# The end of a state-space and mixture-of-experts layer rebuilt: output projection in parts

**Profile.** How to read it: one execution, slowest core, us unless ns; L and a number is a source line. 1 busy time by engine, 2 the same in 40 slices (tenths; PEclk the granted TensorE clock), 3 DMA queues, 4 the chain that set the end, 5 groups by cost and what they waited for, 6 DMA issues and landing times. The chain is left out here.

```text
span 1066.6 us, 19357 instructions
## 1 busy us (share of the span) xinstructions
PE 748.2 (70%) x6824; PEld 472.5 (44%) x6824; DVE 926.4 (87%) x842; ACT 562.2 (53%) x847; POOL 577.3 (54%) x391
## 2 busy tenths in 40 slices
PE   1768783024556989999899899989899985423336
PEld 1725352001223656566566566656566652111124
DVE  6579976799999989999999999989899989999963
ACT  0204054543234867787787878878778773112200
POOL 5001147777405566666575676656667566777710
PEclk9689896555555989999999999999999996555558
DMA  9993004783224999999999999999999996333332
GB/s 333 352 341 102 0 31 162 247 283 116 72 53 117 254 280 282 271 289 304 270 288 294 294 281 303 292 261 303 293 284 299 274 294 187 100 101 101 100 111 81
DMA packets 190399, 232.01 MB, mean 218 GB/s; under 512 B 51169, under 2 KB 146786, under 8 KB 190050
## 3 DMA queue, kind: packets, MB, share of 16 engines
q1 hardware_dynamic: 181090, 205.61, 67.7%
q0 software_dynamic: 9216, 25.18, 7.5%
HBM read 153.52 MB, written 77.07 MB: 216 GB/s over the span
## 5 line engine op out<-in xcount | busy, mean ns | idle before, releaser
L949 DVE TENSOR_TENSOR_SCAN H<-ps,U 128x1024 f32<-128x1024 f32 x256 | 582.4, 2285 | 37.5 <-ACT ps L674 33.1
L674 ACT ACTIVATE ps<-ps,Acur 128x1024 f32<-128x1024 f32 x256 | 279.1, 1090 | 236.0 <-PE ps L1113 234.5
L577 POOL TENSOR_TENSOR U<-X,B 128x1024 f32<-128x1024 f32 x100 | 237.2, 2372 | 233.8 <-DMA X<-g_d 160.0
L1113 PE MATMUL ps<-PK,sel 24*128 24x512 bf16 x824 | 158.7, 445 | 208.3 <-DVE H L949 131.8
L1102 PE MATMUL ps<-H,CB 128*32 128x128 f32 x4096 | 240.9, 395 | 5.7 <-DVE H L949 5.7
L1113 PEld LDWEIGHTS ps<-PK,sel 24*128 24x128 bf16 x824 | 43.8, 93 | 315.9 <-issue 279.2
L1102 PEld LDWEIGHTS ps<-H,CB 128*32 128x32 f32 x4096 | 143.7, 130 | 85.4 <-issue 25.6
L577 POOL TENSOR_TENSOR U<-GS,B 128x1024 f32<-128x1024 f32 x50 | 119.6, 2392 | 15.9 <-DVE H L949 11.9
L608 POOL DMA_INDIRECT WE<-yg_d,slot x96 | 93.9, 978 | 39.9 <-issue 22.1
L563 POOL DMA_INDIRECT xg_d<-XN,slot x96 | 98.8, 1029 | 30.0 <-issue 28.8
L1171 PE MATMUL ps<-XT,WE 128*128 128x128 f32 x720 | 102.2, 287 | 16.3 <-DMA WE<-w_exp_dram 16.3
(11 more groups left out here) (146 smaller groups left out, 643.4 us busy)
## 6 DMA issues: line engine op xcount, KB each, us to landing
X<-g_d SPq DMA_DIRECT2D x200, 256.0 KB, 6.2
WE<-w_exp_dram SPq DMA_DIRECT2D x182, 256.0 KB, 4.9
xg_d<-CB SPq DMA_DIRECT2D x23, 1024.0 KB, 11.0
XG<-xg_d SPq DMA_DIRECT2D x92, 256.0 KB, 6.0
yg_d<-YO SPq DMA_DIRECT2D x90, 256.0 KB, 6.2
PK<-pk_d SPq DMA_DIRECT2D x64, 128.0 KB, 5.6
pk_d<-GS SPq DMA_DIRECT2D x16, 256.0 KB, 3.6
X<-x_dram SPq DMA_DIRECT2D x4, 512.0 KB, 5.9
```

The costliest lines, as they stand in the source:

```text
L577: nc.gpsimd.tensor_tensor(U[:, c % 4, :], rows, B2[:, b * L:(b + 1) * L], ALU.mult).then_inc(u_pool, 1)
L674: nc.scalar.activation(a_tile(c), a_tile(c), ACT.Exp, scale=Acur[:, b, pair:pair + 1]).then_inc(a_ready, 1)
L949: V.tensor_tensor_scan(H[:, (s // GRP % 2) * GRP + s % GRP, :], a_tile(s), U[:, s % 4, :], 0.0, ALU.mult, ALU.add).then_inc(scan_done, 1)
L1113: return mm(ps[:, bank, :], sel[32 * g:32 * g + ROWS, c % SUB, :], PK[32 * g:32 * g + ROWS, c // SUB % NPK, :], start=True, stop=True)
```

**Old kernel.**

| | us |
|---|---|
| median of the three timed runs | 1082.25 |
| the profiled execution's own time | 1068.33 |
| its span in the trace | 1066.6 |
| VectorE busy | 926.4 |
| TensorE busy | 748.2 |
| GpSimd busy | 577.3 |
| ScalarE busy | 562.2 |

**Task.**

```
xn  = layernorm(x)
# state space part, on xn
xn2   = layernorm(xn) * norm_w + norm_b
dt    = softplus(low-rank projection of xn2 + bias)          # per channel
h     = exp(dt * A) * h + dt * B * xn2                       # 256 channels x 64 states, in time
y     = sum over states of h * C                             # C repeats with period 64
ssm   = (y + xn * D_param) @ out_proj_w.T
# experts, on xn
shared = relu(xn @ w_up)^2 @ w_down                          # 512 wide
routed = weighted sum of 6 of 64 experts per token
out = x + ssm + shared + routed
```

**Patch.** D * xn is no longer added to y. Instead D times the output weights (`dwo`, two ScalarE operations) is made early, and each tile of the shared experts' down-projection gets two more products, xnT times `dwo`, in the same PSUM accumulation. `wo` gets its own place and is loaded at the start. y is read back from DRAM in five pieces into `X` (unused in the last block): at step 15 of the last block the first 128 channels and 96 of the others, at step 26 the last 32 channels of the first sequence, and behind the block the last two groups, 16 channels each. ScalarE turns them into the order of time, over `xnT` (`turn`): three operations within the last block, two of half the size at the very end. TensorE projects right behind the last `y_rows`: tiles 0 to 7 whole, the first 128 channels of tiles 8 to 14, then their second 128 channels, then tile 15, in PSUM banks 0 to 6 in turn. VectorE adds into `XN` in place and the stores go out from there. The waits for `z2_ready`, `s_yT` and the stores of `YO` go; `y_turned`, `s_y` and `dwo_ready` are new.

```diff
--- before.py
+++ after.py
@@ -133,7 +133,9 @@
                XG[:, 1, :, :].rearrange("p u d -> p (u d)")]
         shared_out = [RL[:, :, :].rearrange("p u t -> p (u t)"), AS[:, :, :].rearrange("p u t -> p (u t)")]
 
-        wo = GS[:, 0, 0:512].rearrange("p (k m) -> p k m", k=2)
+        wo = sb("wo", [P, 2, D])
+        dwo = sb("dwo", [P, 2, D])
+        yT = X[:, :, :].rearrange("p a d -> p (a d)").rearrange("p (h b t) -> p h b t", h=2, b=NBATCH)
 
         sc = U[:, 2, :]
         scb = U[:, 0, :]
@@ -215,7 +217,8 @@
         moe_sq = sem("moe_sq")
         moe_L2 = sem("moe_L2")
         moe_out = sem("moe_out")
-        z2_ready = sem("z2_ready")
+        dwo_ready = sem("dwo_ready")
+        y_turned = sem("y_turned")
         up_mm = sem("up_mm")
         up_relu = sem("up_relu")
         up_sq = sem("up_sq")
@@ -234,7 +237,7 @@
         s_ys = [sem(f"y_stored{b}") for b in range(2)]
         s_mx = [sem(f"moe_loaded{b}") for b in range(MBUF)]
         s_mo = [sem(f"moe_stored{b}") for b in range(MBUF)]
-        s_yT = sem("yT_loaded")
+        s_y = [sem(f"y_{k}_loaded") for k in ("first_half", "second_half", "last_block", "last_groups")]
         s_g = [sem(f"rows_gathered{b}") for b in range(RING)]
         s_os = [sem(f"out_stored{b}") for b in range(2)]
 
@@ -350,6 +353,7 @@
             sp.dma_start(Wproj, xprojT).then_inc(w_in, 16)
             sp.dma_start(Wdt, dtT).then_inc(w_in, 16)
             sp.dma_start(Aneg[:, 0:P], A_l).then_inc(w_in, 16)
+            sp.dma_start(wo[:, :, :], outT).then_inc(wend_in, 16)
             sp.dma_start(wup, w_up.rearrange("(k p) m -> p k m", p=P)).then_inc(wsh_in, 16)
             sp.dma_start(wdn, w_down.rearrange("(k p) m -> p k m", p=P)).then_inc(wsh_in, 16)
             sp.dma_start(bias_b, gbias.partition_broadcast(P)).then_inc(bias_in, 16)
@@ -466,6 +470,18 @@
                         if not (isinstance(F, int) and F < 0):
                             ps_, pblk = ((s - GRP), it) if s >= GRP else (s - GRP + SL, it - 1)
                             store_group(F, pblk, ps_)
+                    if it == BLK - 1 and s == 2 * GRP - 1:
+
+                        sp.wait_ge(u_pool, by_gpsimd(BLK, 0) + 2)
+                        for par in range(2):
+                            sp.wait_ge(s_ys[par], 32 * ((BLK - 1) * 2))
+                        sp.dma_start(yT[:, 0, :, :], ys_d[0:P, :, :]).then_inc(s_y[0], 16)
+                        sp.dma_start(yT[0:P - CH, 1, :, :], ys_d[P:D - CH, :, :]).then_inc(s_y[1], 16)
+                    if it == BLK - 1 and s == 26:
+
+                        for par in range(2):
+                            sp.wait_ge(s_ys[par], 32 * (BLK * 2 - 1))
+                        sp.dma_start(yT[P - CH:, 1, 0, :], ys_d[D - CH:D, 0, :]).then_inc(s_y[2], 16)
                     if moe and s % 2 == 1:
                         i = s // 2
                         m = (it - PRE) * MPI + i
@@ -492,22 +508,16 @@
 
             sp.dma_start(XN[:, :, :], xs_d.rearrange("(k p) d -> p k d", p=P)).then_inc(x_again, 16)
 
-            sp.wait_ge(u_pool, by_gpsimd(BLK, 0) + 2)
-            sp.dma_start(wo, outT).then_inc(wend_in, 16)
             body(BLK - 1, False)
 
-            sp.wait_ge(y_filled, BLK * 4 - 1)
-            for par in range(2):
-                sp.wait_ge(s_ys[par], 32 * ((BLK * 4 - par) // 2))
-            sp.dma_start(H[:, 4:6, :], ys_d[0:P, :, :]).then_inc(s_yT, 16)
+            sp.wait_ge(s_ys[0], 32 * (BLK * 2))
+            sp.dma_start(yT[P - CH:P - CH // 2, 1, 1, :], ys_d[D - CH:D - CH // 2, 1, :]).then_inc(s_y[3], 16)
             store_group(BLK * 4 - 1, BLK - 1, SL - GRP)
-            for par in range(2):
-                sp.wait_ge(s_ys[par], 32 * (BLK * 4 // 2))
-            sp.wait_ge(s_yT, 16)
-            sp.dma_start(H[:, 6:8, :], ys_d[P:2 * P, :, :]).then_inc(s_yT, 16)
+            sp.wait_ge(s_ys[1], 32 * (BLK * 2))
+            sp.dma_start(yT[P - CH // 2:, 1, 1, :], ys_d[D - CH // 2:D, 1, :]).then_inc(s_y[3], 16)
             for k in range(TT):
                 sp.wait_ge(out_ready, k + 1)
-                sp.dma_start(out[k * P:(k + 1) * P, :], YO[:, k % 2, 0, :]).then_inc(s_os[k % 2], 16)
+                sp.dma_start(out[k * P:(k + 1) * P, :], XN[:, k, :]).then_inc(s_os[k % 2], 16)
             for par in range(2):
                 sp.wait_ge(s_os[par], 16 * TT // 2)
             for par in range(MBUF):
@@ -631,6 +641,10 @@
                 n = JN["dpre", q]
                 act.wait_ge(job_done, n + 1)
                 nc.scalar.copy(dpre[:, 512 * q:512 * q + 512], ps[:, job_bank(n), :]).then_inc(act_evac, 1)
+            act.wait_ge(wend_in, 16)
+            for h in range(2):
+                nc.scalar.activation(dwo[:, h, :], wo[:, h, :], ACT.Copy, scale=vec[:, h, 3:4]).then_inc(dwo_ready, 1)
+
             def shared_steps(first, last):
 
                 for s in range(first, last):
@@ -672,6 +686,12 @@
                     act.wait_ge(s_acur[b], (it + c // SL + 1) * 16)
                 act.wait_ge(dt_bcast, it * SL + c + 1)
                 nc.scalar.activation(a_tile(c), a_tile(c), ACT.Exp, scale=Acur[:, b, pair:pair + 1]).then_inc(a_ready, 1)
+
+            def turn(h, b, first, last):
+
+                yv = yT[:, h, b, :].rearrange("p (r c) -> p c r", r=PERIOD)[:, first:last, :]
+                zv = xnT[:, h, b * L:(b + 1) * L].rearrange("p (c r) -> p c r", r=PERIOD)[:, first:last, :]
+                nc.scalar.copy(zv, yv).then_inc(y_turned, 1)
 
             def evac_group(F, par):
                 if isinstance(F, int) and F < 0:
@@ -705,6 +725,14 @@
                         nc.scalar.copy(GS[:, act_slot(c), 512 * k:512 * k + 512], ps[:, 5, :]).then_inc(g_copied, 1)
                     if moe and s == SL - 1:
                         outputs(it, m - 1, MPI - 1)
+                    if it == BLK - 1 and s in (20, 21):
+                        if s == 20:
+                            act.wait_ge(s_y[0], 16)
+                        turn(0, s - 20, 0, PERIOD // 4)
+                    if it == BLK - 1 and s == SL - 1:
+                        act.wait_ge(s_y[1], 16)
+                        act.wait_ge(s_y[2], 16)
+                        turn(1, 0, 0, PERIOD // 4)
                     if s % GRP == 5:
                         evac_group(it * 4 + s // GRP - 1, (s // GRP - 1) % 2)
 
@@ -722,6 +750,9 @@
                 body(it, True)
             body(BLK - 1, False)
             evac_group(BLK * 4 - 1, 1)
+            act.wait_ge(s_y[3], 32)
+            for c in (0, 8):
+                turn(1, 1, c, c + 8)
 
 
         @block.vector
@@ -982,21 +1013,10 @@
 
 
 
-            for h in range(2):
-                dve.wait_ge(s_yT, 16 * (h + 1))
-                for b in range(2):
-                    yv = H[:, 4 + 2 * h + b, :].rearrange("p (r c) -> p r c", r=PERIOD)
-                    xv = xnT[:, h, b * L:(b + 1) * L].rearrange("p (c r) -> p r c", r=PERIOD)
-                    zv = H[:, 2 * h + b, :].rearrange("p (c r) -> p r c", r=PERIOD)
-                    V.scalar_tensor_tensor(zv, xv, vec[:, h, 3:4], yv, ALU.mult, ALU.add).then_inc(z2_ready, 1)
             dve.wait_ge(comb, TT * TOPK)
             for t in range(TT):
                 dve.wait_ge(fin_mm, t + 1)
-                if t < 2:
-                    dve.wait_ge(s_mo[t % 2], 16 * (NPAIR // MBUF + 1))
-                else:
-                    dve.wait_ge(s_os[t % 2], 16 * (t // 2))
-                V.tensor_tensor(YO[:, t % 2, 0, :], ps[:, 2 + t % 4, 0:D], XN[:, t, :], ALU.add)\
+                V.tensor_tensor(XN[:, t, :], ps[:, t % 7, 0:D], XN[:, t, :], ALU.add)\
                     .then_inc(out_ready, 1)
 
 
@@ -1023,8 +1043,13 @@
                 else:
                     pe.wait_ge(up_sq, 4 * q + 4)
                     for k in range(4):
-                        ins = nc.tensor.matmul(o[:, 0:D], hid[k][:, (i - 4) * P:(i - 3) * P], wdn[:, k, :],
-                                               start=(k == 0), stop=(k == 3))
+                        nc.tensor.matmul(o[:, 0:D], hid[k][:, (i - 4) * P:(i - 3) * P], wdn[:, k, :],
+                                         start=(k == 0), stop=False)
+                    t = 4 * q + i - 4
+                    pe.wait_ge(dwo_ready, 2)
+                    for h in range(2):
+                        ins = nc.tensor.matmul(o[:, 0:D], xnT[:, h, t * P:(t + 1) * P], dwo[:, h, :],
+                                               start=False, stop=(h == 1))
                     ins.then_inc(sh_mm, 1)
 
             for n, (kind, q, _) in enumerate(JOBS):
@@ -1209,20 +1234,28 @@
             for it in range(PRE, BLK - 1):
                 body(it, True)
             body(BLK - 1, False)
+            def project(t, h):
+
+                return mm(ps[:, t % 7, 0:D], xnT[:, h, t * P:(t + 1) * P], wo[:, h, :], start=(h == 0), stop=(h == 1))
+
             y_rows(BLK * 4 - 1, SL - GRP, 0, 16)
-
-
             pe.wait_ge(g_used, 2 * by_vector(BLK, 0))
```

(24 more changed lines are left out.)

**After the run.** New time over old: 0.986, so faster.

Twelve runs of the changed kernel have a median of 1064.23 us, twelve of the kernel before 1076.1; the ratio is 0.986 (95% interval 0.982 to 0.990). So the change makes the kernel faster by 1.0 to 1.8%. Ratio and interval come from those runs of each kernel that lie within 1.5% of its fastest, which is why the ratio isn't the quotient of the two medians (0.989). The profiled execution took 1064.66 us with a span of 1062.9.

The account below looks back on a forecast made before the run. At the end TensorE was taken to idle 12 us, then be paced by output stores. 5.8 - 17.4 = -11.6 us, 1068.33 to 1056.7 profiled, carried to the timed median: 1070.6 us, 1.07% less; range 1058 to 1076.

Parts of the forecast that it names:

- TensorE straight into projecting, at the full clock: End: projection follows the last y group without a gap, 64 records at 0.216 us, 13.8 us, done at 1046.5.
- The last group's way is hidden: End: store, read-back and two ScalarE copies lie beside 46 records of projection, 2 to 3 us to spare.
- The end gives 17.4 us: End of the kernel: last sum starts at 1046.6 (to 1047.1) instead of 1063.96.
- The moves within the last block cost nothing: Last block: ScalarE copies, changed SyncE waits and the 1.8 MB read taken as 0; the read's bound 0 to 4 us.
- The preparing stage pays 5.8 us: Preparing stage: extra shared-expert products move the second exponential and all that follows by 5.1 to 6.6 us, at most 8.7.
- The sum carried over to the median: Whole kernel: -11.6 us against the profiled execution, carried to the median of three timed runs, 1070.6 us.
- rival A: Whole kernel: the change comes out as summed, -10.8 to -13 us, about 1069 to 1071.5; chance 0.48.
- C: Preparing stage: its cost is absorbed by a later wait, up to -17 us, 1065; chance 0.09.
- B: Same mechanisms, dearer: low clock through tiles 14 and 15, gathers held up or late last read; about 1074; chance 0.38.
- D: End: clock doesn't stay up, 64 records take 27.5 us, the end gives 3.7 us; 1084.4; chance 0.05.

Follow-up runs that it names:

- The experiment without overlap: Changed kernel, but TensorE waits for all five turned pieces of y ahead of its first projection; end 33.6 us, ratio 0.997 to the kernel before.
- The reordered kernel: Changed kernel with shared-expert steps in another order on TensorE and ScalarE; first scan at 223.0, ratio 0.984 to the kernel before.
- the preparing part alone: Kernel before plus `dwo` and the two extra products per tile, old end with VectorE only turning y; first scan at 234.1, ratio 1.008.

**Why the prediction was right.**

The forecast was 1070 us, 1.07% less, with a range of 1058 to 1076 and 0.52 on faster by over 1%; measured were 1064.23 us and 1.4% less (1.0 to 1.8). Step by step:

**TensorE straight into projecting, at the full clock.** Right. 64 x 0.216 = 13.8 us was forecast and 14.08 measured, and the clock was at 1.00 ahead of the first product. The experiment without overlap shows the clock's share: 2.3 us.

**The last group's way is hidden.** Right, with sizes a little off in both directions: the read took 2.0 us, not 2.7, the copies 1.03 each, not 0.6 to 1.0. VectorE's row pointed to the upper end, but line 991 hasn't the same pattern: it reads xnT and writes z at every 64th element and reads y contiguously, where these copies read every 16th. That its factor, 1.67, suited them is luck in part. They end at 1053.5; the 46th record is at 1046.2 + 46 x 0.216 = 1056.1. The cover is 2.6 us, where 2 to 3 was forecast.

**The end gives 17.4 us.** 17.2, in every one of four profiles with this end and the same order of work. VectorE's sums followed each other at 0.43 us, not 0.49. SyncE's issues, for which 0.33 was taken, took 0.45 where they followed each other; that cost nothing here, as the last store was issued right behind the last sum (1060.7).

**The moves within the last block cost nothing.** Right. From ScalarE's copy of the y of block 6's last group to its copy of the very last one it is 138.6 us before and 138.5 after, and 138.5 to 138.6 in all twelve profiles. From 920 us on the profile lists the same two waits of 0.46 us between VectorE's additions in both kernels, and none for a gather.

**The preparing stage pays 5.8 us.** 6.3 in the two profiles, 6.7 between the means. The first exponential moved by 5.5, not 5.2: TensorE started its second part of the shared steps 0.3 us later (128.12 instead of 127.80). The last two tiles took 7.5 us, within 6.7 to 8.2. That six tiles are hidden ahead of the prefix sums is right: 3.34 us of idle time are left of 7.62, and of the 0.9 us by which the prefix sums start later (116.57 instead of 115.68) only those 0.3 are left behind them. The reordered kernel does the same work and has its first scan earlier than the kernel before (223.0), so it isn't TensorE's work as such that holds the first scan up, but the order of the shared steps on TensorE and ScalarE.

**The sum carried over to the median.** The mechanism was right, and the median came out 6 us below the forecast mainly because the start was too high: 1082.25 us was a median of three; of twelve it is 1076.1. 1076.1 less 11.6 is 1064.5. That this meets 1064.23 so closely is luck in part: in the next series the medians of the same two kernels were 1074.69 and 1059.38, 15 us apart, and the ratio of 0.986 stands for 10.5 to 19.5 us, 15 in the middle. The 10.9 us of the profiles lie near the lower edge; the other 4 us of those 15 are not accounted for by the two stages. The prediction took the high start as a risk of its range and not as the likeliest case. By the microseconds of its two parts rival A was the case that came true, though the time measured is nearer to C's 1065, which only the high start explains; B's dearer terms did not show, C was excluded by the preparing part alone, D by the granted clock.

**What to carry to other kernels.**

Work of one engine moved out of a bare end into an earlier stage is only free where that engine's pace isn't another's wait: of 16 tiles' extra products six were hidden, and ten cost 6 us at the first scan, until another order of the same steps on ScalarE and TensorE made that scan 11.9 us earlier. A round trip through DRAM at the end is best hidden by work that needs only older data, and it also keeps TensorE's clock up; count what is hidden in records and compare it with the round trip. And a single profile of a kernel whose middle is full of DMA can be 8 us off its median, so compare the stages that repeat, not spans alone.

**What the runs showed of the hardware.**

- ScalarE's copy of 1024 fp32 values that reads every 16th element took 1.93 us, the contiguous one 1.04. VectorE's operation that reads one of its two inputs and writes its output at every 64th element took 2.04, one with contiguous operands 1.23.
- A store of 128 KB took SyncE 0.33 us to issue when it came alone, and 0.45 when issues followed each other (median 448 ns in the row of line 526), 0.48 to 0.49 from one to the next. That is slower than VectorE's sums, 0.43 each.
- A read of 16 channels of 4 KB into 16 partitions landed 2.0 us after its issue, an output store after 1.7 to 1.9.
- In the changed kernel the granted clock rose from 0.50 (1.2 GHz) to 1.00 (2.4 GHz) while TensorE made the last y group (mean 0.55 from 1040 to 1045, 1.00 behind that). Without the overlap it was at 0.50 again behind an idle stretch of 7.4 us and stayed there for over 4 us of busy time.
- Between twelve profiles the middle, where the DMA engines are busy to 0.95, differed by 23 us, the end of like kernels by less than 0.1.
